# Residual additions behind the last copy, and another order of work where a graph layer hands over to attention

### What does this kernel compute?

```python
h = relu(layernorm(x)); x = x + L0(h, adj)   # two gnn layers
h = relu(layernorm(x)); x = x + L1(h, adj)   # masked attention, 12 heads
h = relu(layernorm(x)); x = x + L2(h, adj)   # two digcn layers
h = relu(layernorm(x)); x = x + L3(h, adj)   # attention, absolute-value mask, out projection

# a digcn layer
a = softmax(h @ h.T / sqrt(384)); delta = a * adj
attn = delta / (sum(delta) + 1e-10)
ctx = (attn * upper) @ (h @ wl.T + b_l) + diag(attn) * (h @ ws.T + b_s) + (attn * lower) @ (h @ wr.T + b_r)
h = relu(layernorm(ctx) * g + beta)
```

### Which lines change?

In the gcn body the four residual additions move from among the natural copies to behind the last one; the three splits of X change place only where X belongs to attention. In the crossing into attention, GpSimd takes the next norm's root first and weighs the first scores before it shifts the second; ScalarE copies the second bank at once and norms X before it scales the old output; VectorE takes both halves of the statistics first, puts the additions behind the first values copy, and the fourth weight's split last. Two waits for the additions are added at the first group of an attention phase, since its tiles share room with the old output.

```diff
 # GpSimd, to_att
+                norm_root(X)
                 (n_sigma if g.kind == "gnn" else c_sigma)(g)
-                norm_root(X)
                 for t in range(T):
                     affine(g, t)
                 a_shift(F, 0)
+                a_weigh(F, 0)
                 a_shift(F, 1)
-                a_weigh(F, 0)
 # ScalarE, a_keep_p
+                if g.index == 0 and t == 0 and half == 0:
+                    act.wait_ge(st["xr"].sem, st["xr"].base[g.n])
 # ScalarE, to_att
                 a_keep(F, 0)
+                a_keep(F, 1)
+                normed(X, 0, 1)
+                a_keep(F, 2)
+                normed(X, 2, 3)
                 scaled(g, 0, 1)
-                a_keep(F, 1)
+                a_keep(F, 3)
                 scaled(g, 2, 3)
-                a_keep(F, 2)
-                normed(X, 0)
-                a_keep(F, 3)
-                normed(X, 1, 2)
                 a_keep(F, 4)
-                normed(X, 3)
                 a_keep(F, 5)
 # VectorE, a_soft
+                if g.index == 0 and t == 0:
+                    dve.wait_ge(st["xr"].sem, st["xr"].base[g.n])
 # VectorE, c_body
-                add_x(g, 0)
                 turned(0)
-                to_next = X and X.att
-                if to_next:
+                if X and X.att:
                     turned(1)
+                    turned(2)
                 nat(8)
-                add_x(g, 1)
-                turned(2 if to_next else 1)
+                if X and not X.att:
+                    turned(1)
                 nat(9)
-                add_x(g, 2)
-                if not to_next:
+                if X and not X.att:
                     turned(2)
                 nat(10)
-                add_x(g, 3)
                 next_w(F, X, 1)
                 nat(11)
+                add_x(g, 0, 1, 2, 3)
 # VectorE, to_att
-                stats_of(X, 0)
+                stats_of(X, 0, 1)
                 if g.kind == "gnn":
                     n_context(g)
-                    stats_of(X, 1)
+                    shift_of(X)
                     n_scale(g)
                 else:
-                    for k in range(T):
+                    c_gather(g, 0)
+                    shift_of(X)
+                    for k in range(1, T):
                         c_gather(g, k)
                     c_variance(g)
-                    stats_of(X, 1)
                     c_scale(g)
-                shift_of(X)
                 split_w(F.n, 2)
-                add_x(g, 0, 1, 2, 3)
                 a_bias(F)
-                if F.third:
-                    split_w(F.n, 3)
                 split_h(F, X, 0)
                 a_nat(F, 0)
                 split_h(F, X, 1)
+                add_x(g, 0, 1, 2, 3)
                 a_soft(F, 0)
                 a_nat(F, 1)
                 split_h(F, X, 2)
+                a_sums(F, 0)
                 a_nat(F, 2)
                 a_soft(F, 1)
-                a_sums(F, 0)
                 a_nat(F, 3)
+                if F.third:
+                    split_w(F.n, 3)
```

### Where does the old version spend its time?

One profiled execution on the slowest core, in us unless ns is written; L12 is line 12 of the kernel. 1 busy time (PEld: TensorE's weight loads), 2 busy tenths in 40 slices (PEclk: granted clock), 3 DMA queues, 4 the chain that ended last, 5 costly groups with the idle time before them and its releaser, 6 DMA issues.

```text
span 2922.8 us, 64340 instructions
## 1 busy us (share of the span) xinstructions
PE 2767.9 (95%) x26048; PEld 2337.1 (80%) x26048; DVE 1962.4 (67%) x4550; ACT 1035.7 (35%) x1985; POOL 961.9 (33%) x874
## 2 busy tenths in 40 slices
PE   6999999999989999999999999999998899999997
PEld 5888888888878888887888888888887777877776
DVE  4455445555567677778777776777777777777775
ACT  2333333333334444444333332222222344433342
POOL 1222113444443333333111110334344344444443
PEclk9999999999999999999999999999999999999999
DMA  3222332333421211221222223222332111111101
GB/s 95 69 69 76 100 106 83 99 109 109 128 70 36 72 48 49 72 73 57 71 71 71 61 88 111 70 92 81 103 103 86 37 36 49 48 48 48 36 26 36
DMA packets 197320, 211.45 MB, mean 72 GB/s; under 512 B 72736, under 2 KB 197024, under 8 KB 197024
## 3 DMA queue, kind: packets, MB, share of 16 engines
q1 hardware_dynamic: 197024, 207.33, 23.1%
HBM read 131.80 MB, written 75.50 MB: 71 GB/s over the span
## 4 chain that ended last, share of the span: by engine, by line
PE 72%; DVE 15%; issue 6%; POOL 4%; ACT 2%; DMA 1%; SPq 0%; DVEq 0%; POOLq 0%; ACTq 0%
PE psum L672 27%; PE psum L675 25%; DVE v_x L1504 4%; PE psum L723 3%; PE psum L990 3%; PE psum L660 2%; PE psum L840 2%; PE psum L885 2%; PE psum L829 2%; DVE room L1535 2%; PE psum L975 2%; PE psum L739 2%; POOL room L507 1%; POOL room L505 1%; PE psum L861 1%
## 5 line engine op out<-in xcount | busy, mean ns | idle before, releaser
L675 PE MATMUL psum<-fast 128*128 128x384 f32 x5760 | 1103.7, 343 | 60.4 <-DVE v_x L1504 28.1
L675 PEld LDWEIGHTS psum<-fast 128*128 128x128 f32 x5760 | 994.7, 189 | 129.6 <-DVE v_x L1504 39.3
L672 PE MATMUL psum<-fast 128*128 128x512 f32 x3456 | 861.7, 400 | 11.4 <-ACT room L1191 4.9
L672 PEld LDWEIGHTS psum<-fast 128*128 128x128 f32 x3456 | 637.1, 189 | 166.8 <-issue 22.7
L526 POOL TENSOR_TENSOR room<-room 128x768 f32<-128x768 f32 x128 | 188.8, 1475 | 418.4 <-DVE room L1541 260.2
L1642 DVE TENSOR_TENSOR room<-psum,rows 128x384 f32<-128x384 f32 x384 | 212.2, 553 | 120.4 <-PE psum L675 119.8
L1135 ACT ACTIVATE room<-psum 128x512 f32<-128x512 f32 x192 | 114.7, 597 | 391.3 <-PE psum L672 391.3
L660 PE MATMUL psum<-mask,z_sb 128*128 128x128 f32 x1152 | 177.7, 285 | 55.1 <-ACT z_sb L1116 21.9
L1116 ACT ACTIVATE z_sb<-x_ring,negb,rstd 128x384 f32<-128x384 f32 x256 | 168.0, 701 | 119.4 <-DVE negb L1367 119.4
L1504 DVE TENSOR_TENSOR v_x<-psum,rows 64x192 f32<-64x192 f32 x512 | 181.4, 354 | 27.9 <-PE psum L675 22.6
L660 PEld LDWEIGHTS psum<-mask,z_sb 128*128 128x128 f32 x1152 | 130.4, 143 | 85.9 <-issue 32.7
(11 more groups left out here) (96 smaller groups left out, 3575.0 us busy)
## 6 DMA issues: line engine op xcount, KB each, us to landing
x_ring<-x_mid SPq DMA_DIRECT2D x64, 768.0 KB, 4.6
x_mid<-x_ring SPq DMA_DIRECT2D x48, 768.0 KB, 4.0
x_ring<-x_in SPq DMA_DIRECT2D x32, 768.0 KB, 4.7
z_mid<-x_ring SPq DMA_DIRECT2D x32, 768.0 KB, 4.1
z_sb<-z_mid SPq DMA_DIRECT2D x32, 768.0 KB, 6.5
out<-x_ring SPq DMA_DIRECT2D x16, 768.0 KB, 3.9
w_raw<-w_all SPq DMA_DIRECT2D x19, 576.0 KB, 7.1
adjc<-adj SPq DMA_DIRECT2D x64, 128.0 KB, 3.9
```

Source lines behind the costliest of these rows:

```text
L672: mm = nc.tensor.matmul(dst, wpart[s_][:, c, c_out * P:(c_out + 1) * P], hpart[:, c, 0:GT], start=(k == 0), stop=(k == 3 * C - 1))
L675: mm = nc.tensor.matmul(dst[:, 0:H], hpart[:, c, row:row + P], wpart[s_][:, c, :], start=(k == 0), stop=(k == 3 * C - 1))
```

### How long did it take before?

| what | before |
|---|---|
| median of 3 runs | 2923.13 us |
| profiled execution, its own time | 2924.59 us |
| its span | 2922.8 us |
| TensorE (PE) busy | 2767.9 us, 95% |
| VectorE (DVE) busy | 1962.4 us, 67% |
| ScalarE (ACT) busy | 1035.7 us, 35% |
| GpSimd (POOL) busy | 961.9 us, 33% |
| chain that ended last | PE 72%, DVE 15%, issue 6%, POOL 4% |
| PE busy in 1500 to 1530 us (first gcn layer) | 29.57 us of 30, clock 1.00 |
| PE busy in 1950 to 1980 us (second gcn layer) | 28.90 us of 30, clock 1.00 |
| PE busy in 840 to 870 us (gnn to att1) | 24.95 us of 30, clock 0.83 |
| PE busy in 2250 to 2280 us (gcn to att3) | 21.98 us of 30, clock 0.86 |

### Did it help?

The kernel now needs 0.60% less time.

The kernel takes 2906.40 us (median of 4 runs, 2904.32 to 2908.89), against 2924.47 us before (median of 4). The ratio is 0.9940, 95% interval 0.9927 to 0.9952: 18 us faster. The forecast was 2904 us, in a range of 2897 to 2911.

A forecast was written before the change was run, and what follows sets the result against it. The prediction took TensorE, busy 95% of the span, to set the pace, so only its waits could be removed. Gains of 10 + 7 + 2 = 19 us off 2923 gave 2904 us, range 2897 to 2911.

The forecast's parts named there:

- their place in VectorE's queue: Second gcn layer: a residual addition ahead of each copy makes TensorE wait; four additions, about 2.2 us, fit VectorE's later idle.
- the two waits: Second gcn layer: TensorE's waits for VectorE's copies, 0.50 and 0.19 us a group, removed in 15 groups, about 10 us.
- the move creates no wait in the layer: Second gcn layer: putting the additions behind the last copy creates no wait, as VectorE idles 3.18 us before its next gather.
- the forecast's own case for a slower kernel: Crossings lose over 10 us each, the clock falls, late stores delay loads: about 2932 us; chance of slower 0.02.
- the crossing to att3, with the last body of the layer: Second gcn layer into attention: shorter waits for bank copies, values copy and weighted scores, net about 7 us.
- the 4.9 us of waiting for ScalarE: Crossing to att3: TensorE's wait for ScalarE to empty the second and third projection banks; the second is now emptied at once.
- The forecast wait of about 4 us: Crossing to att3: additions and score work together before the second values copy create a new wait of about 4 us.
- the crossing to att1 brings about 2 us: First crossing: 1.8 us bank wait and much of a 2.4 us split wait go, additions delay second values copy; about 2 us remain.
- 10 + 7 + 2 = 19 us: Whole kernel: second gcn layer 10, crossing to att3 with last body 7, first crossing 2, together 19 us off 2923.

The follow-up runs named there:

- a repeat: The changed kernel run once more without any edit, on the same chip as the run with the early z load: 2905.56 us, ratio 0.9934 to the kernel before.

### Why was the prediction right?

**What the change does to the time, and the main cause.** The kernel went from 2924.5 to 2906.4 us because, in the second gcn layer, VectorE no longer does a residual addition ahead of each copy that empties a TensorE bank. With only that body changed the kernel took 2910.0 us, 14.2 us less; with only the crossings changed it took 2920.2 us, 4.1 us less. The period of a group in the middle of the layer fell from 27.87 to 26.80 us in every run with the additions behind the last copy. The other edit of that body, a split that comes one copy earlier, acts only in the layer's last body and was not run alone.

**That the additions cost because of their place in VectorE's queue: right, and shown.** Another explanation was that they ran beside GpSimd's passes, which slow VectorE: one addition took 0.79 us there, where the others took 0.55. With all four moved ahead of the last copy instead of behind it, they ran as fast as behind it (1.96 us for four), and the period still rose to 27.29 us, because one copy stood behind them. The slowing is real, but small in the sum: over nine groups the casts, splits and additions took VectorE 7.28 us a group before and 6.90 after. By that estimate it accounts for at most 0.37 of the 1.07 us; how much exactly was not measured apart. The Trainium skill, "SBUF — State Buffer", section "SBUF: two separate sides", says that VectorE and GpSimd share one pair of ports as an exclusive lock. The trace agrees in that the same cast of a split takes 0.42 us with GpSimd idle and 1.11 us beside its pass: that cast starts at 1982.14 us and ends 0.28 us after the pass does.

**That the two waits are worth 0.69 us a group, about 10 us: the mechanism right, the size too small.** The gain is 1.07 us a group, 15.0 us in 14 groups. The wait rows give only the idle time ahead of a projection. Before, the two projections that waited started 1.99 us apart, while five in a row start every 1.63 us (45 matmuls in 8.17 us); each interruption costs 0.1 to 0.2 us more than its row. The period, start to start, would have shown that more was at stake: the first gcn layer ran at 26.53 us a group against 27.87, a difference of 1.34 us. That is a bound and not the gain, since the first layer also lacks GpSimd's passes, and the changed layer stays 0.27 us above it.

**That the move creates no wait in the layer: wrong.** The additions end later, so the old group's store is issued later: 0.98 us after the first product of the mix, where it had been 1.40 us ahead of it. The loads behind it on the same queue come later too, as the forecast's own case for a slower kernel had warned. In one group the z load has two rows and two weight matrices in front of it, and there TensorE stood 2.6 us and the group took 30.24 us. With the z load issued first that group took 26.8 us and the kernel 2901.7 us, against 2905.6 for the changed kernel on the same chip. With the store issued 0.54 us ahead of the mix the wait was 0.19 us. The loss was 3.4 us in the profiled run and 3.0 in a repeat. It was 1.6 us with a wait of 1.7 us in the run that also put the fourth bank's copy first in the crossing; there the granted clock stayed at 1.00 behind the wait, and in the profiled run it was 0.50.

**That the crossing to att3, with the last body of the layer, brings about 7 us: too much.** It brought 4.1 us in the profiled run and 6.4 us in a repeat. In the profiled run most of it was the last body, 32.03 us before and 28.47 after (28.51 in the repeat). Of its two waits for splits, 1.56 and 1.71 us, the first shrank to 0.97 and the second went. But part of the difference was the clock: with only the crossings changed this body, in the old order and with nearly the same waits (1.56 and 1.82 us), took 30.77 us. One projection there ran at a granted clock of 0.50 in the kernel before, and at 1.00 in the other run. The rows of both:

```profile
2237.60 3.25 PE L675 MATMUL psum<-fast 128*128 128x384 f32 x9
2239.04 1.86 PE L675 MATMUL psum<-fast 128*128 128x384 f32 x9
```

So about 2.3 of the 3.56 us belong to the new order, by this one comparison, and the rest to the clock in the profiled run of before.

The crossing itself brought 0.5 us in the profiled run and 2.9 us in a repeat (49.53 us before, 49.04 and 46.64 after). The step that failed is that the early copy of the second bank ends the 4.9 us of waiting for ScalarE, which were 4.2 us for the second bank and 0.7 us for the fourth, taken for the third. The early copy left the whole wait to the fourth bank, whose copy stood behind two scalings that wait for the old layer's variance. In att3 the fifth projection needs the bank of the fourth, since the slot between them is kept for the output projection. The wait was 3.7 us, and the two projections behind it ran in 7.25 us instead of 4.38. With that copy put first the wait fell to 0.69 us, the crossing to 42.70 us and the kernel to 2901.5 us. The additions at the end of the body and the two halves of the statistics also delay the variance: the first gather starts 3.99 us after the mix begins, not 2.22. The forecast wait of about 4 us ahead of the second values copy came, at 3.2 us and 4.8 us in a repeat.

**That the crossing to att1 brings about 2 us: the waits right, the gain smaller.** The traces give 1.2 us, and 0.5 us in a repeat. The copy wait of 1.8 us and a split wait of 2.4 us went, and 3.9 us for the second values copy came.

**The sum, and the luck in it.** 10 + 7 + 2 = 19 us was forecast and 18.1 us measured, but the terms were off in opposite ways. In the profiled pair the 14 groups gave 15.0 us and lost 3.4 to the load, so 11.6 against 10; the last body and the crossing to att3 gave 4.1 against 7, the crossing to att1 1.2 against 2. That is 16.9 us, and the profiled pair differs by 15.7 us of span. The missing 1.2 us lie in phases that the change does not touch. There the stretch from the first att1 product to the first gcn mix took 506.25 us in the profile of before, and 508.4 to 508.7 us in the seven other traces. That the total came within 1 us is thus partly luck: a gain underestimated by about 5 us stood against a loss of 3.4 us that the sum left out. The two parts measured alone, 14.2 and 4.1 us, add up to 18.3 us.

### What carries over to other kernels?

Where two banks alternate, put into the copying engine's queue only what feeds TensorE until the last copy, and the rest in its idle stretch behind; then look what that delays, here a store with loads behind it in the same queue, and the first work of the next phase. Size such a change by the period from start to start, with a stretch of the same kernel without the extra work as a bound, and not by the wait rows alone. When an order is changed to end a wait, follow the bank rule one projection further and see which copy is next to stand behind something slow.

### What did the runs show of the hardware?

In the crossing to att3 TensorE's granted clock falls to half at 2246.4 us, before TensorE goes on at 2247.07 us from a wait of 3.69 us, and the wait costs more than its length. Windows of the kernel after (us, busy, granted clock as a share of full speed, DMA share, GB/s), before and behind the wait for the fourth bank:

```profile
2236.00:2243.00 7.00, 7.00 (x43) 1.00 0.73 229
2247.00:2255.00 8.00, 7.69 (x22) 0.61 0.00 0
```

and the same stretch behind the wait in the repeat:

```profile
2247.00:2255.00 8.00, 7.56 (x29) 0.79 0.00 0
```

Full speed is the level of 2.4 GHz and half is 1.2 GHz; 0.61 and 0.79 are means of stretches at both. TensorE had waited 3.69 and 3.68 us, yet the two projections took 7.25 and 5.91 us. With a wait of 0.69 us they ran at full speed, 4.38 us. So the same kernel with the same wait loses between 1.5 and 2.9 us there. This may be one reason why its four runs spread over 4 us, which was not tested.
